# Moving low halves, normalisations and the C blocks between GpSimd, VectorE and ScalarE, a new order of the steady chunk, and a spread set-up, in a fused Mamba, attention and mixture-of-experts kernel

## The diff under test

Set-up: the two buffers of scan operands are cleared by GpSimd and VectorE at once, and their loads wait for these two alone; ScalarE's queue issues part of the loads. TensorE makes the MLP's bias during chunk 0 and not ahead of it. The weights' low halves go from GpSimd to VectorE, those of the experts in four pieces. Steady part: the data's low halves go from GpSimd to VectorE, three normalisations (FFN1, FFN2, LN2) from VectorE to ScalarE as scale and shift, with two more tiny GpSimd instructions each, and the C blocks from VectorE to GpSimd. TensorE's, ScalarE's and VectorE's lists of a chunk get a new order, and the last step, which has the second MoE alone, lists of its own. The diff, cut:

```diff
-            sp.wait_ge(pool_set.sem, POOL_SETS)
+            sp.wait_ge(rows_set.sem, 2)
             load_x_rows(sp, 0, 0)
-            for u in range(GROUPS_U):
+            for u in range(1, GROUPS_U):
...
-                    if u % GROUPS_U == 0:
+                    if u % GROUPS_U == 0 and not first:
...
-            pool.memset(brows[:].bitcast(f32), 0.0).then_inc(pool_set.sem, 1)
-            pool.memset(xrows[:].bitcast(f32), 0.0).then_inc(pool_set.sem, 1)
+            pool.memset(xrows[:].bitcast(f32), 0.0).then_inc(rows_set.sem, 1)
...
+                if k in (FFN1, FFN2, LN2):
+                    pool.tensor_tensor(minus[:, k], mv[:, k, :, 0], neg[:], ALU.mult).then_inc(ve_done[k].sem, 1)
+                pool.wait_ge(ve_done[k].sem, ve_done[k].after(c, 2 if k in (FFN1, FFN2, LN2) else 1))
                 pool.tensor_tensor(rstd[:, k], ve[:, k], mhalf[:], ALU.pow).then_inc(rstd_done[k].sem, 1)
+                if k in (FFN1, FFN2, LN2):
+                    pool.wait_ge(rstd_done[k].sem, rstd_done[k].after(c, 1))
+                    pool.tensor_tensor(shift[:, k], minus[:, k], rstd[:, k], ALU.mult).then_inc(shift_done[k].sem, 1)
...
-            def low_set(c, k):
-                whole, parts = (late_turn, late_fT_parts) if k in (T_MLP, T_FFN2) else (turn, fT_parts)
-                pool.wait_ge(tcopied[k].sem, tcopied[k].after(c, 1))
-                pool.wait_ge(tcopied_hi[k].sem, tcopied_hi[k].after(c, 1))
-                low(parts[:, LO], whole[:], parts[:, HI]).then_inc(t_lo[k].sem, 1)
...
+            def set_cblk(i, u):
+
+                q = u % PARTS
+                step4 = 4 * YCOLS + B
+                first = q * (QT * YCOLS + 2 * B)
+                place = cblk[:, first:first + 2 * step4].rearrange("p (h c) -> p h c", c=step4)[:, :, 0:4 * YCOLS].rearrange(
+                    "p h (t c) -> p h t c", c=YCOLS)
+                pool.tensor_tensor(place[:, :, :, 0:B],
+                                  cT[:, bass.ds(i * CT + u * QT, QT)].rearrange("p (h t) -> p h t", h=2).unsqueeze(3).broadcast_to([P, 2, 4, B]),
+                                  g["own_batch"][:].unsqueeze(1).unsqueeze(1).broadcast_to([P, 2, 4, B]), ALU.mult).then_inc(cblk_set.sem, 1)
+
+            def step(i, c, late):
+
+                def next_cblk(u):
+                    if i is None:
+                        return
+                    if not (isinstance(i, int) and i == 0 and u == 0):
+                        pool.wait_ge(y_made.sem, y_made.after(i, QT // YSTEPS * u))
+                    set_cblk(i + (u + PARTS - 1) // UNITS, (u + PARTS - 1) % UNITS)
...
+                next_cblk(0)
+                add_to_normed()
+                add_to_tokens()
+                rstd_of(c, MAMBA)
+                rstd_of(c, FFN1)
+                rstd_of(late, FFN2)
+                next_cblk(1)
+                next_cblk(2)
+                next_cblk(3)
+                rstd_of(c, OUTER)
+                rstd_of(c, LN1)
+                next_cblk(4)
+                rstd_of(c, LN2)
+                add_mlp_bias()
+                next_cblk(5)
+                next_cblk(6)
+                next_cblk(7)
+                add_attention()
...
+            act.wait_ge(rows_set.sem, 2)
+            load_b_rows(act, 0, 0)
             act.wait_ge(g["back_in"], BACK_IN)
+            f_flat = flat("f_w1")
+            PIECE = E * KD * F // W_PIECES
+            for n in range(W_PIECES):
+                part = slice(n * PIECE, (n + 1) * PIECE)
+                act.activation(whi["f_w1"][:, part], f_flat[:, part], ACT.Copy).then_inc(weights_hi.sem, 1)
+            load_x_rows(act, 0, 1)
+            load_tokens(act, 0)
...
+            def ln_apply(c, k, src, dst, done):
+                if c is None:
+                    return
+                act.wait_ge(shift_done[k].sem, shift_done[k].after(c, 1))
+                for tile in range(TILES):
+                    act.activation(dst[:, tile], src[:, tile], ACT.Identity, bias=shift[:, k, tile:tile + 1],
+                                   scale=rstd[:, k, tile:tile + 1]).then_inc(done.sem, 1)
...
+                ln_apply(c, FFN1, res, turn, xf_done[0])
+                copy_hi(c, T_FFN1)
                 copy_set(c, T_FFN1)
-                copy_hi(c, T_FFN1)
                 relu(c, 0, 0)
                 relu(c, 0, 1)
                 copy_comb(c, 0)
+                ln_apply(late, FFN2, x3, late_turn, xf_done[1])
                 relu(c, 0, 2)
...
+                ln_apply(c, LN2, a_t, late_turn, yl_done)
                 copy_hi(c, T_MLP)
+                spread_kv(c)
+                copy_y(i)
                 gelu(c, 0)
-                copy_y(i)
-                spread_kv(c)
...
+                        if 2 <= n < 2 + MLP // P:
+                            mlp_bias(n - 2)
...
                 u(0)
+                mlp_first(late, 1)
+                turn_y()
                 u(1)
-                turn_y()
                 mlp_second(0)
+                u(2)
                 mamba()
-                mlp_first(late, 1)
-                u(2)
+                u(3)
+                mlp_second(1)
                 mlp_first(late, 2)
-                mlp_second(1)
-                u(3)
                 mlp_first(late, 3)
                 mlp_second(2)
                 u(4)
                 mlp_second(3)
                 u(5)
                 tpose_set(c, T_FFN1, xf_done[0])
+                u(6)
                 y(0)
+                u(7)
                 gate(c, 0)
                 if late is None:
...
+            dve.memset(brows[:].bitcast(f32), 0.0).then_inc(rows_set.sem, 1)
+            dve.memset(decayed_state[:, 0:HALF], 0.0).then_inc(stepped.sem, 1)
+            dve.memset(decayed_state[:, HALF:D], 0.0).then_inc(stepped.sem, 1)
...
+            def first_layer_low(n):
+
+                part = slice(n * (E * KD * F // W_PIECES), (n + 1) * (E * KD * F // W_PIECES))
+                dve.wait_ge(weights_hi.sem, n + 1)
+                dve.tensor_tensor(flat("f_w1", g["lows"])[:, part], flat("f_w1")[:, part], whi["f_w1"][:, part].bitcast(f32),
+                                  ALU.subtract).then_inc(weights_lo.sem, 1)
...
-                u, at = divmod(s, QT)
-                if at == QT - 1:
-                    if not (isinstance(i, int) and i == 0 and u == 0):
-                        dve.wait_ge(y_made.sem, y_made.after(i, QT // YSTEPS * u))
-                    set_cblk(i + (u + PARTS - 1) // UNITS, (u + PARTS - 1) % UNITS)
...
+                if c is None and late is None:
+                    first_layer_low(0)
+                    first_layer_low(1)
+                    scan(0, 24)
+                    mlp_bias_add()
+                    scan(24, 32)
+                    first_layer_low(2)
+                    scan(32, 40)
+                    first_layer_low(3)
+                    scan(40, 56)
+                    mlp_low()
+                    scan(56, CT)
+                    return
...
+                def low_half(c, k):
+                    if c is None:
+                        return
+                    whole, parts = (late_turn, late_fT_parts) if k == T_FFN2 else (turn, fT_parts)
+                    dve.wait_ge(tcopied[k].sem, tcopied[k].after(c, 1))
+                    dve.wait_ge(tcopied_hi[k].sem, tcopied_hi[k].after(c, 1))
+                    dve.tensor_tensor(parts[:, LO], whole[:], parts[:, HI].bitcast(f32), ALU.subtract).then_inc(t_lo[k].sem, 1)
+
+                def low_half_mlp():
+                    if c is None:
+                        return
+                    dve.wait_ge(tcopied_hi[T_MLP].sem, tcopied_hi[T_MLP].after(c, 1))
+                    dve.tensor_tensor(late_fT_parts[:, LO].rearrange("p k q -> p (k q)"), TB[:],
+                                      late_fT_parts[:, HI].bitcast(f32).rearrange("p k q -> p (k q)"), ALU.subtract).then_inc(t_lo[T_MLP].sem, 1)
...
-                scan(0, 1)
+                if c is None and late is not None:
+                    add_mlp()
+                    ln_stats(late, FFN2, x3, x3_done, (1, 1))
+                    low_half(late, T_FFN2)
+                    routing(late, 1)
+                    set_acc(late, 1, x3, x3)
+                    for e in range(E):
+                        add_expert(late, 1, e, x3)
+                    return
+
+                scan(0, 2)
                 gate_y()
-                scan(1, 4)
+                scan(2, 5)
                 add_tokens()
                 ln_stats(c, MAMBA, res, h_done, (1, 1))
-                scan(4, 6)
+                scan(5, 7)
...
                 add_attention()
                 ln_stats(c, LN2, a_t, xr_done, (1, 1))
+                add_expert(late, 1, 6, x3)
                 scan(59, 60)
                 add_states()
-                ln_apply(c, LN2, a_t, late_turn, yl_done)
-                add_expert(late, 1, 6, x3)
-                scan(60, 64)
+                scan(60, 63)
+                low_half_mlp()
```

(115 more changed lines are left out.)

174 lines of the change are left out of this document (82 added, 92 removed).

## The computation

```python
def step(s, t):                                   # 1024 steps, state 4 x 256 x 32
    x_t, b_t, c_t = t
    s = jnp.clip(s * A + b_t[:, None, :] * x_t[:, :, None], -10.0, 10.0)
    return s, jnp.sum(c_t[:, None, :] * s, axis=-1)
...
    x = x + _L0_attn_a_ref(_layernorm(x), ...)    # projections, convolution, the scan, silu gate, out_w, layer norm
    x = x + _L0_ffn_ref(_layernorm(x), ...)       # 8 experts 256->256->256, relu, the two best by score
    x = x + _L0_attn_b_ref(_layernorm(x), ...)    # layer norm, causal Performer attention, layer norm, MLP 256->1024->256 (gelu)
    x = x + _L0_ffn_ref(_layernorm(x), ...)       # the same experts again
```

## Where the time went without the edit

| what | value |
|---|---|
| time, median of 3 runs | 2078.96 us (2078.39 to 2079.06) |
| the profiled execution's own time, and its span | 2081.47 us, 2079.7 us |
| busy over the span: TensorE, VectorE, ScalarE, GpSimd | 91%, 81%, 23%, 12% |
| 420 to 520 us (steady): TensorE, VectorE, ScalarE, GpSimd busy | 96.53, 89.69, 22.75, 11.26 us; granted clock 1.00 |
| 820 to 920 us (steady): the same | 96.50, 89.75, 22.75, 12.66 us; granted clock 1.00 |
| 180 to 200 us (chunk 0): TensorE, VectorE, GpSimd busy | 5.17, 17.39, 9.79 us; granted clock 0.50 |
| 1920 to 2000 us and 2000 to 2080 us (no scan): TensorE busy | 73.29 and 67.04 us |

### Profiler output for the unedited kernel

How to read it: one execution, slowest core, us unless ns; L and a number is a source line. 1 busy time by engine, 2 the same in 40 slices (tenths; PEclk the granted TensorE clock), 3 DMA queues, 4 the chain that set the end, 5 groups by cost and what they waited for, 6 DMA issues and landing times.

```text
span 2079.7 us, 58214 instructions
## 1 busy us (share of the span) xinstructions
PE 1902.1 (91%) x18240; PEld 1601.8 (77%) x18240; DVE 1680.7 (81%) x6370; ACT 474.0 (23%) x1037; POOL 258.0 (12%) x337
## 2 busy tenths in 40 slices
PE   7774588999999999999999999999999999999998
PEld 3442366888888888888888888888888888887887
DVE  4546878898989898998988898989899889889342
ACT  4331011212131212222221212121222212121212
POOL 0003011111010101011111111010101011111110
PEclk9885587999999999999999999999999999999999
DMA  7750100001001010101000100101010100000000
GB/s 244 247 147 29 32 23 18 23 14 32 15 18 29 13 29 18 28 19 28 19 23 19 28 14 21 26 16 30 14 28 19 28 19 24 22 23 8 7 3 10
DMA packets 100871, 72.98 MB, mean 35 GB/s; under 512 B 64744, under 2 KB 94448, under 8 KB 99568
## 3 DMA queue, kind: packets, MB, share of 16 engines
q1 hardware_dynamic: 100592, 69.39, 11.6%
HBM read 45.74 MB, written 23.59 MB: 33 GB/s over the span
## 4 chain that ended last, share of the span: by engine, by line
PE 73%; DVE 6%; issue 3%; ACT 1%; DVEq 0%; POOL 0%; POOLq 0%
PE bank L1118 25%; PE bank L1105 20%; PE bank L1019 5%; PE bank L1034 4%; PE bank L1191 4%; DVE decayed_state L1466 3%; PE bank L1244 3%; PE bank L1052 3%; PE bank L1089 2%; PE bank L1072 1%; PE bank L1205 1%; PE bank L1224 1%; PE bank L1178 1%; PE bank L1198 1%; PE bank L1255 1%
## 5 line engine op out<-in xcount | busy, mean ns | idle before, releaser
L1466 DVE TENSOR_TENSOR decayed_state<-state,decay 128x128 f32<-128x128 f32 x2048 | 577.2, 323 | 2.6
L1476 DVE CUSTOM_DVE_ANT_0 state<-decayed_state,bank 128x128 f32<-128x128 f32 x2048 | 505.5, 287 | 63.3 <-PE bank L1019 49.3
L1118 PE MATMUL bank<-f_w_sb,hs_whole 128*128 128x256 f32 x2048 | 493.9, 384 | 0.6 <-ACT hs_whole L928 0.5
L1118 PEld LDWEIGHTS bank<-f_w_sb,hs_whole 128*128 128x128 f32 x2048 | 372.0, 190 | 68.1 <-issue 11.5
L928 ACT ACTIVATE hs_whole<-bank,f_b_sb 128x256 f32<-128x256 f32 x512 | 214.5, 470 | 796.6 <-PE bank L1105 796.6
L1019 PE MATMUL bank<-xrows,brows 128*128 128x256 f32 x1024 | 265.5, 349 | 48.4 <-DVE state L1476 39.2
L1019 PEld LDWEIGHTS bank<-xrows,brows 128*128 128x128 f32 x1024 | 177.6, 202 | 82.5 <-issue 31.9
L1034 PE MATMUL bank<-state,cblk 128*32 128x256 f32 x2048 | 149.4, 413 | 39.5 <-DVE state L1476 36.9
L808 POOL TENSOR_TENSOR m_ve<-m_mv,m_eps 128x2 f32<-128x2 f32 x96 | 19.7, 205 | 1243.3 <-DVE m_mv L1499 1243.3
L1105 PE MATMUL bank<-fT_parts,f_w_hi 128*128 128x256 f32 x1024 | 173.5, 292 | 0.0
L1105 PE MATMUL bank<-late_fT_parts,f_w_hi 128*128 128x256 f32 x1024 | 169.6, 289 | 0.0
(11 more groups left out here) (151 smaller groups left out, 2392.0 us busy)
## 6 DMA issues: line engine op xcount, KB each, us to landing
xrows<-xs_dram SPq DMA_DIRECT2D x512, 32.0 KB
brows<-bs_dram SPq DMA_DIRECT2D x1024, 2.0 KB
xt<-in_x SPq DMA_DIRECT2D x4, 1024.0 KB, 7.8
xn_dram<-xn SPq DMA_DIRECT2D x4, 1024.0 KB, 5.5
z_dram<-zT SPq DMA_DIRECT2D x4, 1024.0 KB, 4.1
f_w_sb<-in_f_w SPq DMA_DIRECT2D x2, 2048.0 KB
xs_dram<-xhi SPq DMA_DIRECT2D x4, 1024.0 KB, 4.6
xs_dram<-xlo SPq DMA_DIRECT2D x4, 1024.0 KB, 8.1
```

Source lines behind the costliest of these rows:

```text
L1118: last = pe.matmul(bank_[:, tile * D:(tile + 1) * D], hs_whole[:, slot, m, tile * P:(tile + 1) * P], w(m), start=(m == 0 and tile == 0 and ...
L1466: dve.tensor_tensor(decayed_state[:, part], state[:, (s - 1) % RING, part], decay[:, part], ALU.mult).then_inc(decayed.sem, 1)
L1476: dve._custom_dve(add_sat, out=state[:, s % RING, part], in0=decayed_state[:, part], in1=U[s // 2 % 2][:, s % 2 * D + h * HALF:s % 2 * D + ...
```

## Measured

The edit saved 2.8% of the run time.

The kernel after takes 2020.98 us (median of 4 runs, 2015.46 to 2024.73) against 2079.01 us before (2078.39 to 2080.8): the ratio is 0.9717, 95% interval 0.9694 to 0.9741, a gain of 58 us.

The account below looks back on a forecast made before the run. TensorE was taken to set the pace, busy about 96.5 of 100 us in steady chunks. Savings of 21 (steady chunks) + 7 (set-up) + 5 (chunk 0) + 3 (end) = 36 us gave 2043 us, 8 in 10 between 2015 and 2066.

Parts of the forecast that it names:

- Where the steady loss sits: Chunk's end: TensorE waits for VectorE's last scan steps, 2.4 us in each of 13 chunks; GpSimd slows VectorE there.
- What takes the loss away: Steady chunk: three subtractions leave GpSimd, six normalisation instructions leave VectorE, relieving VectorE by about 3 us net.
- this way to lose: Steady chunk: normalisations ahead of relus on ScalarE, low halves ahead of scan steps on VectorE; some 2 us, 2095 us total.
- The size of the steady gain: Steady chunks: 1.5 us a chunk off TensorE's idle time, about 21 us over 14 chunks; its busy time unchanged.
- The first scan inputs, minus 7 us: Set-up: earlier loads and fewer bias matmuls ahead bring the first scan inputs forward, minus 7 us.
- Chunk 0, minus 5 us: Chunk 0: the stall of about 12.6 us becomes VectorE's own subtractions, some 7 to 9 us, minus 5 us.
- The end without a scan, minus 3 us: Scan-free end of the kernel: shorter low halves gain perhaps 3 us.

## Review

### Why the prediction was right in its direction and wrong in its cause

The prediction was 2043 us (2015 to 2066), 36 us faster; measured were 2020.98 us, 58 us faster. The main cause of the gain is one that it didn't name: two GpSimd adds of 128x512, which prepare the next step's tokens, were moved by one wait each from the end of a chunk to a place behind it. With these two waits alone the old kernel fell from 2081.27 to 2044.15 us; with the adds put back early the new kernel rose from 2020.98 to 2051.24 us. The other cause is the new set-up, worth some 20 us: with the old set-up put back the new kernel took 2042.61 us. The two alone, on the old division of work and with each engine's list in its old order, gave 2025.27 us, where the whole change gave 2020.98. That the measured time lies inside the stated range is in part luck: most of the steady gain was credited to work whose move brought no time that the runs can show.

- *Where the steady loss sits: right.* It was said that TensorE waits 2.4 us at each chunk's end for VectorE's last scan steps, and that these are stretched by GpSimd. With the two adds moved and nothing else, that wait fell to 0.66 us.
- *What takes the loss away: wrong.* The prediction credited the three low halves taken from GpSimd and the six normalisations taken from VectorE. In the old timeline the three GpSimd instructions beside the last scan steps were one low half (1.28 us) and the two adds (1.33 and 1.31 us). The low half that stays on GpSimd costs little once the adds are gone: a wait of 0.65 us. The prediction read "work taken from GpSimd" as less work in total, where the row to read was which instruction stands beside which. It put the relief of VectorE at about 3 us a chunk, and the size was not the trouble: of two kernels that differ in the division of work, the one with the new division had VectorE busy for 4.0 us a chunk less (the C blocks make 1.5 of it), and it was 24 us slower. It had the engines' lists in their old order, and TensorE then waited 1.76 us in each chunk for the LN2 normalisation on ScalarE; the new lists gave that back. The prediction had named this way to lose, at 2 us a chunk, but with the opposite order in ScalarE's list: it feared normalisations ahead of relus that TensorE needs, and in the trace the normalisation stood behind a relu that waited for TensorE.
- *The size of the steady gain: 1.5 us a chunk and 21 us in all forecast; 2.9 us in a steady chunk and 40.6 us over 15 steps measured.* Most of what was missing is the clock. The prediction held TensorE's 96.5 busy us in 100 for fixed since its matmuls don't change. It left out that behind 10 of the 13 waits of 2.40 us TensorE's granted clock was 0.55 to 0.71 over the next 3.8 us. With the adds moved the wait was 1.74 us a chunk shorter, the clock stayed at 1.00, and the same matmuls took 1.08 us a chunk less. The Trainium skill's page "TensorE: Matmul & The Clock Gate" (Part 1) gives a core's clock two levels, 1.2 and 2.4 GHz, while at most two cores of its die are busy. The trace agrees: at a granted clock of 0.54 sixteen output matmuls took 1.85 us where 1.07 us is usual.
- *The first scan inputs, minus 7 us: right.* They came 15.0 us after the main part began, now 8.1 us after it.
- *Chunk 0, minus 5 us: mis-sized.* From the first scan inputs to the end of chunk 0 it took 78.0 us, then 65.2 us: minus 12.8 us. The stall of 12.6 us beside GpSimd's weight low halves was gone; VectorE's decay instructions fell by 14.3 us in all (46.0 to 31.7). The low halves on VectorE were put at 7 to 9 us "at the rate" of the steady rows; that rate, 411 ns for 256 columns, would give 9.9 us for 6,144. They took 7.1 us (4.8 for the four pieces of the experts, 2.3 for the MLP), 6.0 of them on this stretch, as the first piece began ahead of it. Two terms were put at nothing: the C blocks that left VectorE, 1.8 us, and VectorE's waits, 2.9 us less.
- *The end without a scan, minus 3 us: wrong.* It took 156.1 us before and 156.4 us after. In the last step TensorE waits for the normalised tokens 3.69 us before and 4.46 us after: they now come from ScalarE, behind a further GpSimd step. That this is what used up the gain of the shorter low half was not tested on its own.

Why a moved add is free at its new place: the Trainium skill's page "SBUF — State Buffer" (Who interferes with whom) says that a VectorE instruction with two inputs in SBUF contends with a GpSimd instruction that reads SBUF, and one with at most one SBUF input, outside the two-port modes, does not. The traces agree: the decay, with both inputs in SBUF, took 2.40 us for a pair beside a low half and the first of these adds, and 2.23 us beside the two adds in the new kernel with the adds early, instead of 0.49. The gating, with one input in PSUM, took 1.26 to 1.28 us for four beside the same add, and 1.27 us without it.

### What to carry to other kernels

When one engine stretches another, list the instructions that run beside the stretched ones on the chain before deciding which work to move: here two waits, with no work removed, were worth 37 of 58 us. A large GpSimd instruction is best released by a signal of a phase in which VectorE reads PSUM or runs statistics, not as soon as its data is there. A wait of TensorE is worth more than its length where the granted clock drops behind it, so the windows behind the wait belong in the sum, and those of every chunk: here they differ from one chunk to the next. Work that moves to another engine also takes a place in that engine's list, and what stands ahead of it there can make it late.

### What the runs showed of the hardware that was not expected

- GpSimd's 128x512 add (1.28 us) and four VectorE instructions with one operand in PSUM (1.28 us) ran at the same time with neither slowed; two GpSimd instructions of this size in a row, beside VectorE's decay with both operands in SBUF, held a pair for 2.23 to 2.40 us instead of 0.49.
- Waits of TensorE of about 2 us were often, but not always, followed by the lower clock (mean granted clock over the next 3.8 us, steady chunks): after waits of 2.40 us in the kernel before 0.55 to 0.71 in 10 of 13 cases and 1.00 in 3; after waits of 2.03 to 2.05 us with the adds put back early 0.55 to 0.73 in 9 of 13 and 1.00 in 4; after waits of 1.76 us (new division, old lists) and of 0.65 to 0.70 us (old kernel, adds later) 1.00 in 13 of 13 each. What decides within the first two groups is not shown.
